# First attention of a two-layer graph network: half of the PSUM evictions moved to ScalarE

## The edit

Of each group of eight units the odd ones are still evicted by VectorE into `context`. The even ones are evicted by ScalarE, scaled by the reciprocal, into four places of a new tile `scaled`, seven units behind its exponentials. During the next group VectorE sums the four places in two additions and adds the outcome to `context` in a third; only then is the group stored. `inverse` has four tiles instead of two. The float32 units are 2 in 16 instead of 3. TensorE's loop body starts with the products instead of the scores, with eight units of scores ahead of the loop instead of seven.

```diff
--- before.py
+++ after.py
@@ -479,8 +479,9 @@
     MASK_AHEAD = 5
     EVICT_LAG = 2
     AHEAD = MASK_AHEAD + S_RING
+    ACT_LAG = MASK_AHEAD + EVICT_LAG
     assert BODY_UNITS % P_RING == 0 and NCH % O_RING == 0 and AHEAD < P_RING and PAIR_COUNT > 2
-    assert EVICT_LAG < O_RING
+    assert EVICT_LAG == 2 and O_RING == 4 and NCH % 2 == 0 and NCH // 2 == 4
     with ExitStack() as ctx:
         sb, ps, sem = allocators(nc, ctx, "attend0")
 
@@ -492,8 +493,9 @@
         whole = [sb(f"whole{i}", [P, NT, DV], F32) for i in range(2)]
         probs = [sb(f"probs{i}", [P, KT, QG], F32) for i in range(P_RING)]
         rest = [sb(f"rest{i}", [P, KT, QG], F16) for i in range(P_RING)]
-        inverse = [sb(f"inverse{i}", [P, QT], F32) for i in range(2)]
+        inverse = [sb(f"inverse{i}", [P, QT], F32) for i in range(O_RING)]
         context = [sb(f"context{i}", [P, QT, DH], F32) for i in range(2)]
+        scaled = [sb(f"scaled{i}", [P, NCH // 2, QT, DH], F32) for i in range(2)]
         s_ps = [ps(f"s_ps{i}", [P, KT, QG], F32) for i in range(S_RING)]
         o_ps = [ps(f"o_ps{i}", [P, QT, P], F32) for i in range(O_RING)]
 
@@ -505,7 +507,10 @@
         rest_ready = sem("rest_ready")
         probs_free = sem("probs_free")
         inverse_ready = sem("inverse_ready")
-        evicted = sem("evicted")
+        even_evicted = sem("even_evicted")
+        odd_evicted = sem("odd_evicted")
+        partly_summed = sem("partly_summed")
+        summed = sem("summed")
         context_stored = [sem(f"context_stored{i}") for i in range(2)]
         sp_held = sem("sp_held")
         block = ctx.enter_context(nc.Block())
@@ -515,7 +520,7 @@
             return u // HEAD_UNITS, u % HEAD_UNITS // NCH, u % NCH
 
 
-        BY_REST = [u % 16 not in (4, 9, 14) for u in range(BODY_UNITS)]
+        BY_REST = [u % 16 not in (5, 13) for u in range(BODY_UNITS)]
 
         def rest_count(it, u):
 
@@ -550,7 +555,7 @@
                 sp.dma_start(whole[i][:].rearrange("p t d -> p (t d)"), v_at).then_inc(v_loaded[i], DMA)
 
             def store_group(b, h, g):
-                hold(sp, evicted, O_RING + NCH * (NQ * (H * b + h) + g + 1), sp_held)
+                hold(sp, summed, 2 + NQ * (H * b + h) + g + 1, sp_held)
                 dst = s.ctx[bass.ds(b, 1), g * QG:(g + 1) * QG, h * DH:(h + 1) * DH]
                 sp.dma_start(dst.rearrange("o (t p) d -> p (o t) d", p=P), context[g % 2][:]
                              ).then_inc(context_stored[g % 2], DMA)
@@ -598,7 +603,7 @@
                     pe.wait_ge(probs_ready, BODY_UNITS * it + u + 1)
                 else:
                     pe.wait_ge(rest_ready, rest_count(it, u))
-                pe.wait_ge(evicted, BODY_UNITS * it + u + 1)
+                pe.wait_ge((even_evicted, odd_evicted)[u % 2], BODY_UNITS // 2 * it + u // 2 + 1)
                 upper = probs[u % P_RING][:].bitcast(BF16)
                 for t in range(QT):
                     to = o_ps[u % O_RING][:, t, :]
@@ -618,24 +623,49 @@
                 mm.then_inc(probs_free, 1)
 
             pe.sem_inc(probs_free, P_RING)
-            for u in range(AHEAD):
+            for u in range(AHEAD + 1):
                 scores(0, u)
             with pe.Fori(0, PAIR_COUNT - 1) as it:
                 for u in range(BODY_UNITS):
-                    scores(it, u + AHEAD)
                     products(it, u)
+                    scores(it, u + AHEAD + 1)
             for u in range(BODY_UNITS):
-                if u + AHEAD < BODY_UNITS:
-                    scores(PAIR_COUNT - 1, u + AHEAD)
                 products(PAIR_COUNT - 1, u)
+                if u + AHEAD + 1 < BODY_UNITS:
+                    scores(PAIR_COUNT - 1, u + AHEAD + 1)
 
         @block.scalar
         def _(act):
-            with act.Fori(0, PAIR_COUNT) as it:
+            def exponentiate(it, u):
+                act.wait_ge(masked, BODY_UNITS * it + u + 1)
+                nc.scalar.activation(probs[u % P_RING][:], probs[u % P_RING][:], ACT.Exp, bias=c.exp_bias[:],
+                                     scale=SCALE).then_inc(probs_ready, 1)
+
+            def evict_even(it, u):
+                group, j = u // NCH, u % NCH
+                act.wait_ge(inverse_ready, BODY_UNITS * it + u + 1)
+                if j == 0:
+                    act.wait_ge(summed, GROUPS * it + group + 1)
+                for t in range(QT):
+                    last = nc.scalar.activation(scaled[group % 2][:, j // 2, t, :], o_ps[u % O_RING][:, t, 0:DH],
+                                                ACT.Identity, scale=inverse[u % O_RING][:, t:t + 1])
+                last.then_inc(even_evicted, 1)
+
+            def step(it, u, first):
+                exponentiate(it, u)
+                at = (it, u - ACT_LAG) if u >= ACT_LAG else (it - 1, u - ACT_LAG + BODY_UNITS)
+                if at[1] % 2 == 0 and (u >= ACT_LAG or not first):
+                    evict_even(*at)
+
+            act.sem_inc(even_evicted, 2)
+            for u in range(BODY_UNITS):
+                step(0, u, first=True)
+            with act.Fori(1, PAIR_COUNT) as it:
                 for u in range(BODY_UNITS):
-                    act.wait_ge(masked, BODY_UNITS * it + u + 1)
-                    nc.scalar.activation(probs[u % P_RING][:], probs[u % P_RING][:], ACT.Exp, bias=c.exp_bias[:],
-                                         scale=SCALE).then_inc(probs_ready, 1)
+                    step(it, u, first=False)
+            for u in range(BODY_UNITS - ACT_LAG, BODY_UNITS):
+                if u % 2 == 0:
+                    evict_even(PAIR_COUNT - 1, u)
 
         @block.vector
         def _(dve):
@@ -651,29 +681,50 @@
                     op0=ALU.max, op1=ALU.min).then_inc(masked, 1)
 
             def invert(it, u):
-                count = BODY_UNITS * it + u
-                dve.wait_ge(probs_free, P_RING + count + 1)
-                if not (isinstance(count, int) and count < 2):
-                    dve.wait_ge(evicted, O_RING + count - 1)
-                nc.vector.reciprocal(inverse[u % 2][:], o_ps[u % O_RING][:, :, DH]).then_inc(inverse_ready, 1)
-
-            def evict(it, u):
-                count = BODY_UNITS * it + u
+                dve.wait_ge(probs_free, P_RING + BODY_UNITS * it + u + 1)
+                nc.vector.reciprocal(inverse[u % O_RING][:], o_ps[u % O_RING][:, :, DH]).then_inc(inverse_ready, 1)
+
+            def evict_odd(it, u):
                 group, j = u // NCH, u % NCH
                 i = group % 2
-                dve.wait_ge(inverse_ready, count + 1)
-                if j > 0:
-                    dve.wait_ge(evicted, O_RING + count)
+                dve.wait_ge(inverse_ready, BODY_UNITS * it + u + 1)
+                if j > 1:
+                    dve.wait_ge(odd_evicted, BODY_UNITS // 2 * it + u // 2 + 2)
                 elif not (isinstance(it, int) and it == 0 and group < 2):
                     dve.wait_ge(context_stored[i], DMA * (NQ * it + group // 2))
                 for t in range(QT):
-                    part, factor = o_ps[u % O_RING][:, t, 0:DH], inverse[u % 2][:, t:t + 1]
-                    if j == 0:
+                    part, factor = o_ps[u % O_RING][:, t, 0:DH], inverse[u % O_RING][:, t:t + 1]
+                    if j == 1:
                         last = nc.vector.tensor_scalar(context[i][:, t, :], part, factor, None, ALU.mult)
                     else:
                         last = nc.vector.scalar_tensor_tensor(out=context[i][:, t, :], in0=part, scalar=factor,
                                                               in1=context[i][:, t, :], op0=ALU.mult, op1=ALU.add)
-                last.then_inc(evicted, 1)
+                last.then_inc(odd_evicted, 1)
+
+            def add_even(it, group, stage):
+                i = group % 2
+                if stage == 0:
+                    dve.wait_ge(even_evicted, 2 + NCH // 2 * (GROUPS * it + group + 1))
+                    nc.vector.tensor_tensor(scaled[i][:, 0:2], scaled[i][:, 0:2], scaled[i][:, 2:4], ALU.add
+                                            ).then_inc(partly_summed, 1)
+                elif stage == 1:
+                    dve.wait_ge(partly_summed, 2 * (GROUPS * it + group) + 1)
+                    nc.vector.tensor_tensor(scaled[i][:, 0], scaled[i][:, 0], scaled[i][:, 1], ALU.add
+                                            ).then_inc(partly_summed, 1)
+                else:
+                    dve.wait_ge(partly_summed, 2 * (GROUPS * it + group) + 2)
+                    dve.wait_ge(odd_evicted, 2 + NCH // 2 * (GROUPS * it + group + 1))
+                    nc.vector.tensor_tensor(context[i][:], context[i][:], scaled[i][:, 0], ALU.add
+                                            ).then_inc(summed, 1)
+
+            def finish_unit(it, u, first):
+                group, j = u // NCH, u % NCH
+                if u % 2:
+                    evict_odd(it, u)
+                elif j > 0 and group > 0:
+                    add_even(it, group - 1, j // 2 - 1)
```

(13 more changed lines are left out.)

## What the kernel has to compute

```python
kc = k.reshape(B, H, Nc, CHUNK, Dh)
vc = v.reshape(B, H, Nc, CHUNK, Dh)
scores = jnp.einsum('bhnd,bhjcd->bhnjc', q, kc) / jnp.sqrt(jnp.asarray(Dh, dtype=q.dtype))
scores = jnp.clip(scores, -10.0, 10.0)
mask = adj_matrix.reshape(N, Nc, CHUNK)[None, None]
scores = jnp.where(mask == 0, jnp.asarray(-10.0, scores.dtype), scores)
attn = jax.nn.softmax(scores, axis=-1)
ctx = jnp.einsum('bhnjc,bhjcd->bhnd', attn, vc)
```

## Baseline

| What | Value |
|---|---|
| profiled execution, its own time | 4274.95 us |
| its span | 4272.1 us |
| VectorE (DVE) busy, whole kernel | 3695.7 us, 87% |
| TensorE (PE) busy, whole kernel | 3744.1 us, 88% |
| ScalarE (ACT) busy, whole kernel | 2650.2 us, 62% |
| GpSimd (POOL) busy, whole kernel | 1808.7 us, 42% |
| masks begun between 1000 and 1500 us | 242 |
| VectorE idle before reciprocals, 1000 to 1500 us | 18.3 us, 8.3 of it after TensorE's products |
| GpSimd's rest, one unit (128x1024) | 1895 ns, 832 of them |
| granted TensorE clock, 1000 to 1500 us | 0.99 |

### Its profile

One profiled execution on the slowest core, in us unless ns is written; L12 is line 12 of the kernel. 1 busy time (PEld: TensorE's weight loads), 2 busy tenths in 40 slices (PEclk: granted clock), 3 DMA queues, 4 the chain that ended last, 5 costly groups with the idle time before them and its releaser, 6 DMA issues. The chain is left out here.

```text
span 4272.1 us, 160696 instructions
## 1 busy us (share of the span) xinstructions
PE 3744.1 (88%) x66260; PEld 2842.9 (67%) x66260; DVE 3695.7 (87%) x8698; ACT 2650.2 (62%) x2393; POOL 1808.7 (42%) x1064
## 2 busy tenths in 40 slices
PE   7988789888898989898888998996888988888986
PEld 4555455555555555555555656884888988888986
DVE  5666699999999999999999998873888988988986
ACT  3333455555555555555555554774988888888885
POOL 1111477777777777777777775331000000000000
PEclk9999899999999999999999999998999999999998
DMA  6767421212212212122121213663212122122121
GB/s 208 235 222 227 127 59 35 59 42 53 60 35 61 49 45 61 35 60 55 41 59 37 58 35 123 229 204 129 81 50 89 46 78 89 54 69 89 54 69 61
DMA packets 360135, 370.91 MB, mean 87 GB/s; under 512 B 157552, under 2 KB 324592, under 8 KB 353264
## 3 DMA queue, kind: packets, MB, share of 16 engines
q1 hardware_dynamic: 359408, 360.31, 28.6%
HBM read 222.89 MB, written 137.36 MB: 84 GB/s over the span
## 5 line engine op out<-in xcount | busy, mean ns | idle before, releaser
L709 POOL TENSOR_TENSOR attend_rest<-attend_probs 128x1024 f16<-128x1024 f32 x832 | 1576.1, 1895 | 551.1 <-ACT attend_probs L637 516.5
L637 ACT ACTIVATE attend_probs<-attend_probs,const_exp_bias 128x1024 f32<-128x1024 f32 x1024 | 1176.5, 1149 | 951.0 <-DVE attend_probs L648 950.8
L648 DVE SCALAR_TENSOR_TENSOR attend_probs<-attend_s_ps,layer_clip_mask 128x1024 f32<-128x1024 f32 x1024 | 1227.2, 1199 | 21.5 <-PE attend_s_ps L588 21.1
L1403 PE MATMUL attend_acc<-attend_high,attend_positive 128*128 128x65 bf16 x8192 | 1084.0, 196 | 107.8 <-DVE attend_negative L1488 48.1
L1403 PE MATMUL attend_acc<-attend_low,attend_positive 128*128 128x65 f16 x8192 | 1084.1, 196 | 42.0 <-issue 41.6
L1403 PE MATMUL attend_acc<-attend_high,attend_negative 128*128 128x65 bf16 x8192 | 1083.8, 196 | 9.2 <-issue 9.1
L1403 PE MATMUL attend_acc<-attend_low,attend_negative 128*128 128x65 f16 x8192 | 1083.5, 197 | 7.1 <-issue 6.8
L1435 ACT ACTIVATE attend_sign<-attend_src_row,attend_factors 128x2048 int8<-128x2048 f32 x512 | 988.1, 1989 | 143.6 <-DVE attend_positive L1483 128.0
L1403 PEld LDWEIGHTS attend_acc<-attend_high,attend_positive 128*128 128x128 fp8e4 x8192 | 822.0, 100 | 114.2 <-issue 111.6
L614 PEld LDWEIGHTS attend_o_ps<-attend_values,attend_probs 128*128 128x128 bf16 x6656 | 612.7, 97 | 358.4 <-issue 324.5
L1403 PEld LDWEIGHTS attend_acc<-attend_low,attend_positive 128*128 128x128 fp8e4 x8192 | 812.1, 99 | 45.4 <-issue 45.4
(11 more groups left out here) (131 smaller groups left out, 5947.2 us busy)
## 6 DMA issues: line engine op xcount, KB each, us to landing
attend_src_row<-src_rows SPq DMA_DIRECT2D x32, 1024.0 KB, 4.9
v_ones<-finish_v SPq DMA_DIRECT2D x16, 1072.0 KB, 8.3
attend_value_rows<-v_ones SPq DMA_DIRECT2D x32, 536.0 KB, 3.4
v_split<-project_v_out SPq DMA_DIRECT2D x32, 520.0 KB, 3.0
v_whole<-project_v_sum SPq DMA_DIRECT2D x32, 520.0 KB, 4.9
attend_values<-v_split SPq DMA_DIRECT2D x32, 520.0 KB, 6.2
attend_whole<-v_whole SPq DMA_DIRECT2D x32, 520.0 KB, 7.9
project_x_in<-in_x SPq DMA_DIRECT2D x32, 512.0 KB, 5.9
```

Of the source, the lines that this page charges most:

```text
L637: nc.scalar.activation(probs[u % P_RING][:], probs[u % P_RING][:], ACT.Exp, bias=c.exp_bias[:], scale=SCALE).then_inc(probs_ready, 1)
L648: nc.vector.scalar_tensor_tensor(out=probs[u % P_RING][:], in0=s_ps[u % S_RING][:], scalar=-RAW_CLIP, in1=c.clip_mask[:, KT * j:KT * (j + ...
L709: nc.gpsimd.tensor_tensor(rest[u % P_RING][:], p[:], p[:].bitcast(BF16)[:, :, 1::2], ALU.subtract).then_inc(rest_ready, 1)
L1403: mm = nc.tensor.matmul(to[:, side * DV:(side + 1) * DV], matrices[side][:, j2, cols], part[:, side, j, :], start=first, stop=False, skip_ ...
```

## Forecast, written ahead of the run

The prediction took the limit to pass from VectorE to ScalarE at about 1.91 us a unit, gaining 0.155 us on each of 1,024 units, 160 us in all: 4,110 us, range 4,010 to 4,220.

## Measured

The kernel now needs 2.2% less time.

The changed kernel takes 4178.6 us, the median of 4 runs (4173.61 to 4182.5), beside 4269.85 us for the kernel before (4 runs, 4268.39 to 4276.42). The ratio is 0.9783, with a 95% interval of 0.9766 to 0.98. So it is faster by 91 us, where 160 were forecast. The profiled execution took 4176.68 us, its span 4174.9 (before: 4272.1).

What follows compares the result with a forecast made beforehand.

Steps and rivals of the forecast that it cites:

- VectorE's share: First attention, VectorE: minus 0.385 for evictions, plus 0.17 for sums, gives 1.77 us a unit, about 1.84 with idle time.
- the idle time that was carried over: First attention, VectorE: 18.3 us idle before reciprocals in 500 us, 0.08 us a unit, kept after the change.
- my 1.3 us: VectorE's three added sums per eight units, one 128x512 and two 128x256, estimated at 1.3 us together.
- ScalarE as the new limit: First attention: four 64-column activations at 0.35 us bring ScalarE to 1.85 us a unit, about 1.91 with waits.
- 2.066 us a unit: First attention before the change: starting pace, from 242 masks in 500 us.
- ScalarE frees the PSUM places later: First attention: PSUM released after the exponential of seven units on, with about 2 us of slack for TensorE; nothing added.
- Only its loop seam moves: TensorE's loop in the first attention: same cyclic order, only the place where the loop body ends moves; no time added.

## Review

### Why the prediction was right in its direction, and where its sum failed

**Main cause.** The kernel is faster because VectorE, which sets the pace of the first attention, gave half of its PSUM evictions to ScalarE: eight units take 14.73 us instead of 16.07 away from the loop ends, which over 128 groups of eight is 172 us. Some 103 us of that are lost again at the loop ends, where an engine branches back to the start of its 64-unit body: each of some 14 costs 11.4 us in place of 4.0. Another 24 us came from a stage that the change doesn't touch. With fewer float32 units alone, and all evictions left on VectorE, the period stayed at 15.95 us; TensorE's shorter work by itself thus brings about 15 us of the 172. The evictions moved with the float32 units left at 3 in 16 weren't run. TensorE is busy 14.11 of the 14.73 us already, so how much of the gain would be left with its longer work stays open.

**VectorE's share: right.** The forecast took 0.77 us for one eviction off every second unit, added 0.17 for the sums, and came to 1.77 us a unit, 1.84 with idle time. Measured are 1.84. Part of the agreement is luck in the shares: the idle time that was carried over, 0.08, was mostly that of loop ends. What fills its place is the waiting inside the sums. Away from the loop ends these occupy 0.63, 0.79 and 0.45 us of a group, read from start to start, or from start to end for the second, against my 1.3 us; at the loop ends they reach 1.82 us.

**ScalarE as the new limit: wrong, and the term of the sum that was mis-sized.** The forecast let ScalarE set the pace at 1.91 us a unit. I took 0.35 us for an activation of 64 columns with its own scale, from copies and activations of 256 columns and more, and so 1.4 us for four, 1.91 us a unit with waits. The four take 0.79 us from start to start:

```profile
1452.46 0.91 ACT L650 ACTIVATE attend_scaled<-attend_o_ps,attend_inverse 128x64 f32<-128x64 f32 x4
1453.25 1.16 ACT L641 ACTIVATE attend_probs<-attend_probs,const_exp_bias 128x1024 f32<-128x1024 f32 x1
```

The mean length of one alone is 307 ns, but the next begins before it ends: 0.2 us each. ScalarE needs about 1.55 us a unit (2 x 1.15 + 0.79, halved) and is no limit. This error made the forecast gain too small by 0.07 us a unit, 72 us in all. Against it stands that the forecast set out from 2.066 us a unit, an average with the loop ends in it; away from them it is 2.01, which takes 58 us off again. 160 + 72 - 58 = 174, close to the 172 measured away from the loop ends. That ScalarE frees the PSUM places later cost next to nothing, as forecast: TensorE waited once for such a release, 1.8 us in all.

**"Only its loop seam moves": wrong, and the largest loss that one edit gives back.** The forecast saw that TensorE's cyclic order stays and priced the moved loop end at nothing. With TensorE's loop put back alone the changed kernel takes 4142.21 us instead of 4178.6, and the first attention 40 us less. TensorE stands 2.8 us at its loop end. In the old order that pause falls on the wait for a mask, which in the changed kernel is 3.8 us long and covers all of it; in the new order the pause comes behind that wait. The same reordering in the kernel before, where the wait covers only about 1.1 us of the pause, cost 17 us. The Trainium skill, page "Runtime: NRT & Kernel Launch", section "Instruction fetch mechanics", states that instructions are streamed in blocks and that a taken branch to a block outside the window must fetch it first. The trace agrees: each of three adjoining stretches around VectorE's loop end (1504 to 1506.8, 1506.8 to 1509 and 1509 to 1511.3 us) has one packet on instruction queue 14, with shares of 1.0%, 1.1% and 1.2%, where the 45 us before them have one in all. The stretch from 1510.3 to 1515 us, with TensorE's pause, has none on queue 14 and two on queue 8. The first of the three:

```profile
DMA packets 1, 0.01 MB, mean 3 GB/s; under 512 B 0, under 2 KB 0, under 8 KB 0
...
q14 instruction: 1, 0.01, 1.0%
```

**VectorE's loop end was not seen at all.** It pauses 3.3 us there after the change and 1.3 before, though nothing of the diff aims at it. In the changed kernel the second part of the pause (27.0 us in 13 passes) vanished when 32 empty instructions were put ahead of the loop, while the first grew; the stretch of masks fell by 12 us, and by 17 with TensorE's loop put back. The diff changed how many instructions stand ahead of the loop, and so where its body begins. VectorE's longer pause delays the mask that TensorE waits for, so even with TensorE's loop put back a loop end costs 8.6 us against 4.0.

**TensorE's clock at the loop ends.** Windows after (length, busy us of PE, PEld, DVE, ACT, POOL, then the granted clock):

```profile
1507.00:1510.00 3.00, 0.00 (x0) 0.00 (x0) 0.96 (x2) 0.00 (x0) 1.70 (x1) 1.00 0.02 5
...
1512.00:1514.00 2.00, 0.00 (x0) 0.00 (x0) 0.57 (x3) 1.30 (x3) 0.62 (x1) 0.50 0.18 41
1514.00:1518.00 4.00, 3.53 (x53) 2.34 (x54) 1.40 (x2) 0.57 (x1) 1.27 (x1) 0.58 0.02 4
1518.00:1522.00 4.00, 3.82 (x71) 2.29 (x69) 3.77 (x9) 2.99 (x7) 3.09 (x2) 1.00 0.02 4
```

After 3.8 us without a matmul, and one set of scores, the granted clock is 0.50, that is 1.2 GHz, and the products that follow run in part at that level; a pair of score matmuls takes 0.64 us there instead of 0.38. Over the first attention the granted clock is 0.97 after and 0.99 before. So a pause costs more than its length; this part of the loss wasn't measured by itself.

**24 us from untouched code.** The layer-1 attention, from its first to its last sign activation, takes 1221.7 us before and 1197.7 after, with the same instructions. With fewer float32 units alone, which changes the instructions of TensorE and GpSimd ahead of it and none of VectorE's or ScalarE's, it fell to 1203.3 us. TensorE's matmuls of that stage, before and then after:

```profile
its engine sat idle before it (us, times) until:
  issue: 90.6, 61
  DVE attend_negative L1488: 48.1, 13
```

```profile
its engine sat idle before it (us, times) until:
  DVE attend_negative L1542: 81.3, 15
  issue: 44.5, 29
```

TensorE stood 90.6 us with nothing to wait for, in 61 pauses, and 44.5 us after; its waits for VectorE grew meanwhile, so only part of the 46 us was gained. With fewer float32 units alone it was 44.3 us; with the kernel before and only TensorE's loop turned, which leaves as many of its instructions ahead of the stage, 86.7 us and 1222.2 us for the stage. So the gain is pauses of TensorE that went with the code ahead of the stage, as at the loop ends. No run shifted TensorE's code and nothing else. The four other variants of the changed kernel took 1193.0 to 1205.0 us, so some 10 us of such a figure are not to be read.

**The sum.** The forecast of 4,110 us lay 69 us below the measured 4178.6, inside its range of 4,010 to 4,220. Its 160 us stand against +172 from the quiet pattern away from the loop ends, -103 from the loop ends, +24 from untouched code and +4 from an earlier start: 97 us between the two profiled executions, where the medians lie 91 apart. Of the 103, TensorE's loop put back and the 32 empty instructions together gave 57 back (the first attention's masks took 1978.8 us instead of 2035.9); the other 46 weren't isolated. The range held by errors of opposite sign, not because the loop ends had been seen.

### What to carry to other kernels

Reordering the body of a software-pipelined loop is not free even where the cyclic order stays: ask behind which wait the pause at the loop's end will fall, and keep it where the engine waits anyway. A short instruction's mean length is no measure of what it occupies; read it from start to start of a train of such instructions. Before work is replaced by an instruction of VectorE that reads two SBUF tiles, look whether GpSimd is busy, since it may stand for up to a whole GpSimd instruction (here 1.9 us).

### What the runs showed of the hardware

A VectorE sum of two SBUF tiles stands until the GpSimd instruction in progress, which reads SBUF too, is over. In the changed kernel the 128x256 sum took 0.42 us with GpSimd idle and 1.55 beside it. With the sums cut to one column, single ones took 0.14 and 1.60 us. Rows of the changed kernel, VectorE and then GpSimd beside the second sum:

```profile
1510.19 0.42 DVE L717 TENSOR_TENSOR attend_context<-attend_context,attend_scaled 128x256 f32<-128x256 f32 x1
...
1530.98 1.55 DVE L717 TENSOR_TENSOR attend_context<-attend_context,attend_scaled 128x256 f32<-128x256 f32 x1
```

```profile
1530.35 1.89 POOL L763 TENSOR_TENSOR attend_rest<-attend_probs 128x1024 f16<-128x1024 f32 x1 [0.71 <-ACT attend_probs L641]
```

GpSimd ends at 1532.24 and the second sum at 1532.53, 0.29 us later. The masks, which read one PSUM and one SBUF tile, keep 1.18 to 1.23 us throughout. The Trainium skill, page "SBUF — State Buffer", section "SBUF: two separate sides", states that a VectorE instruction with two SBUF inputs and a GpSimd instruction that reads SBUF contend for a port pair, as an exclusive lock that whichever starts first holds for its whole instruction. The trace agrees: a sum of one column has next to nothing to move, so sharing bandwidth would not stretch it to 1.60 us. Seven GpSimd instructions in a row take 13.81 us beside the full sums and 13.12 beside those of one column, as if GpSimd waited for the sums in its turn; no run isolates that.

The same wait ties the engines' phases together: cutting the sums' work to one column made eight units slower, 15.60 us in place of 14.73. And a stage with unchanged instructions moved by 18 to 24 us of 1,200 with the code ahead of it, as TensorE's pauses without a wait fell from about 90 to 44 us.
